# Attention over 1024 positions: the normalised outputs transposed by DMA as fp16 parts, and one third of a projection placed at step 10

## What was changed

The outputs are no longer transposed by TensorE in float32. ScalarE writes the high fp16 part of all of `on` to a new SBUF tile `onh` at step 3 (128x1024), VectorE the low part in two halves at steps 4 and 6, and SyncE issues one transposing transfer of 128x1024 fp16 for each part, at steps 4 and 7, straight into `oT`. The eight transpositions and the two evacuations from bank G1 that a pair had are gone. The first third (4 matmuls) of the first `y` half moves from step 22 to step 10: its table goes from (20, 21, 22) to (10, 20, 21).

```diff
+        onh = sb("onh", [P, 2, NT, P], F16)
-        OT_AT = (6, 14)
-        OT_HI_AT, OT_LO_AT = (9, 17), (11, 18)
-        Y_STEPS = ((20, 21, 22), (25, 26, 27))
+        ON_HI_AT, ON_LO_AT, OT_AT = 3, (4, 6), 7
+        Y_STEPS = ((10, 20, 21), (25, 26, 27))
...
+            def transpose_outputs(pair, part):
+                wait(sp, (on_hi, on_lo)[part], (1, HALVES)[part] * (pair + 1))
+                dst = oT[:, pair // PAIRS % 2, part, pair % PAIRS, :].rearrange("p (t n) -> p t n", n=P)
+                sp.dma_start_transpose(dst, onh[:, part, :, :].rearrange("p t n -> p (t n)")).then_inc(ot_placed, 16)
...
+                        if t in (ON_HI_AT + 1, OT_AT) and has_prev:
+                            transpose_outputs(PAIRS * b + p - 1, int(t == OT_AT))
...
-            def transpose_outputs(at, pair, half, bank):
-                wait(pe, o_evac, at(2 * HEADS, 4 * pair + 4))
-                for j in range(4):
-                    mm = nc.tensor.transpose(bank[:, j * P:(j + 1) * P], on[:, pair % 2, 4 * half + j, :],
-                                             ident32[:, :])
-                mm.then_inc(ot_mm, 1)
...
                             if part == 0 and i == 0:
-                                wait(pe, ot_ready, at(2 * PAIRS, 2 * p))
+                                wait(pe, y_evac, 2 * CT * (b - 1) + 2 * p)
+                                wait(pe, ot_placed, OT_PLACED * (PAIRS * b - 1))
                             elif part == 0:
                                 wait(pe, y_evac, 2 * CT * (b - 1) + 2 * p + 1)
+                            elif part == 1 and i == 0:
+                                wait(pe, ot_placed, OT_PLACED * PAIRS * b)
...
+            def outputs_hi(pair):
+                wait(act, o_evac, 4 * (pair + 1))
+                wait(act, ot_placed, OT_PLACED * pair)
+                nc.scalar.copy(onh[:, 0, :, :], on[:, pair % 2, :, :]).then_inc(on_hi, 1)
...
+            def outputs_lo(pair, half):
+                tiles = slice(4 * half, 4 * half + 4)
+                wait(dve, on_hi, pair + 1)
+                wait(dve, ot_placed, OT_PLACED * pair)
+                nc.vector.tensor_tensor(onh[:, 1, tiles, :], on[:, pair % 2, tiles, :], onh[:, 0, tiles, :],
+                                        ALU.subtract).then_inc(on_lo, 1)
```

More of the change, by code:

```diff
@@ L169, in groupnorm_attention @@
         o_rec, o_evac = sem("o_rec"), sem("o_evac")
-        ot_mm, ot_hi, ot_ready = sem("ot_mm"), sem("ot_hi"), sem("ot_ready")
+        on_hi, on_lo, ot_placed = sem("on_hi"), sem("on_lo"), sem("ot_placed")
+        OT_PLACED = 2 * 16
         y_mm, y_evac = sem("y_mm"), sem("y_evac")
@@ L330, in batch @@
                     has_next = not (last and p == PAIRS - 1)
+                    has_prev = not (first and p == 0)
                     for t in range(PSTEPS):
@@ L351, in _ @@
             at = counts(sp, BATCH)
+            for part in range(2):
+                transpose_outputs(PAIRS * BATCH - 1, part)
             for t in range(CT):
@@ L562, in batch @@
                             project_qk(at, p + 1, group, part, G[0], xpar=(b + (p + 1) // PAIRS) % 2)
[L563 to L570, removed]
                         for i, part in ((i, j) for i in range(2) for j in range(3) if Y_STEPS[i][j] == t):
@@ L613, in _ @@
             values(at, -1)
-            for half in range(HALVES):
-                if half == 0:
+            for i in range(2 * CT):
+                if i == 0:
                     pe.wait_ge(y_evac, 2 * CT * (BATCH - 1))
[L618 to L622, removed]
+                    pe.wait_ge(ot_placed, OT_PLACED * PAIRS * BATCH)
+                elif i > 1:
                     pe.wait_ge(y_evac, 2 * CT * (BATCH - 1) + i - 1)
@@ L647, in evac_v @@
                 nc.scalar.mul(dst, src, V_UNIT).then_inc(v_hi, 1)
-            def evac_ot(at, pair, half, bank, par):
-                wait(act, ot_mm, at(2 * PAIRS, 2 * pair + half + 1))
-                nc.scalar.copy(oT[:, par, 0, pair % PAIRS, half * BANK:(half + 1) * BANK], bank[:, :]).then_inc(ot_hi, 1)
+            def outputs_hi(pair):
+                wait(act, o_evac, 4 * (pair + 1))
+                wait(act, ot_placed, OT_PLACED * pair)
+                nc.scalar.copy(onh[:, 0, :, :], on[:, pair % 2, :, :]).then_inc(on_hi, 1)
             def x_hi(b, t):
@@ L729, in batch @@
                                 evac_qk(at, p + 1, group, G[0])
-                        if t in OT_HI_AT and has_prev:
-                            evac_ot(at, p - 1, OT_HI_AT.index(t), G[1], (b - (p == 0)) % 2)
+                        if t == ON_HI_AT and has_prev:
+                            outputs_hi(PAIRS * b + p - 1)
                         for i in range(2):
@@ L742, in _ @@
             at = counts(act, BATCH)
-            evac_ot(at, -1, 0, G[1], (BATCH - 1) % 2)
-            evac_ot(at, -1, 1, S[0], (BATCH - 1) % 2)
+            outputs_hi(PAIRS * BATCH - 1)
         @block.vector
@@ L877, in outputs @@
                 wait(dve, o_rec, at(2 * HEADS, n + 1))
-                wait(dve, ot_mm, at(2 * PAIRS, 2 * (head // 2) - 2))
+                wait(dve, on_hi, at(PAIRS, head // 2 - 1))
                 nc.vector.tensor_tensor(on[:, head // 2 % 2, 4 * half:4 * half + 4, hd * D:(hd + 1) * D], o[:, :, 0:D],
@@ L1045, in batch @@
                                 split_qk_lo(at, p + 1, group)
-                        if t in OT_LO_AT and has_prev:
-                            split_ot(at, p - 1, OT_LO_AT.index(t), G[1], (b - (p == 0)) % 2)
+                        if t in ON_LO_AT and has_prev:
+                            outputs_lo(PAIRS * b + p - 1, ON_LO_AT.index(t))
                         if t in Y_END_AT and not first:
@@ L1084, in _ @@
             outputs(at, -1, 1)
-            split_ot(at, -1, 0, G[1], (BATCH - 1) % 2)
-            split_ot(at, -1, 1, S[0], (BATCH - 1) % 2)
+            for half in range(HALVES):
+                outputs_lo(PAIRS * BATCH - 1, half)
             for i in range(2 * CT):
```

## What the kernel has to compute

```python
x_norm = group_norm32(x, gamma, beta)                       # 32 groups
qkv = jnp.einsum('oc,bchw->bohw', w_qkv, x_norm) + b_qkv[None, :, None, None]
q, k, v = jnp.split(qkv, 3, axis=1)                         # 8 heads, d = 64, n = 1024
attn = jnp.einsum('bhdn,bhdm->bhnm', q, k) * d ** (-0.5)
attn = jax.nn.softmax(attn, axis=-1)
out = jnp.einsum('bhnm,bhdm->bhdn', attn, v).reshape(b, c, h, w)
proj = jnp.einsum('oc,bchw->bohw', w_proj, out) + b_proj[None, :, None, None]
return x + proj
```

## The kernel as it stood

| | |
|---|---|
| time, median of 3 runs | 3711.53 us |
| the profiled execution: time, span | 3711.47 us, 3709.5 us |
| TensorE (PE) busy | 3565.8 us (96%) |
| VectorE (DVE) busy | 2505.0 us (68%) |
| ScalarE (ACT) busy | 2741.4 us (74%) |
| GpSimd (POOL) busy | 2515.5 us (68%) |
| DMA | 211.19 MB, mean 57 GB/s |
| chain that ended last | PE 89%, DVE 8%, POOL 2%, issue 1% |

### Its profile

The page is one execution under the profiler, slowest core; times in us unless marked ns, Lnnn a source line. Parts: engine busy times, 40 slices in busy tenths (PEclk is TensorE's granted clock), DMA queues, the critical chain, the costliest instruction groups (busy, mean ns, idle before and its releaser), DMA issues.

```text
span 3709.5 us, 103056 instructions
## 1 busy us (share of the span) xinstructions
PE 3565.8 (96%) x42320; PEld 2245.4 (61%) x42320; DVE 2505.0 (68%) x4436; ACT 2741.4 (74%) x4997; POOL 2515.5 (68%) x2108
## 2 busy tenths in 40 slices
PE   3899999999999999999999999999999999999998
PEld 2466666666666666666666666666666666666665
DVE  7776666766667676666666667676666666666664
ACT  4677777777777777777777777777777777777775
POOL 4466666766666666666666666666676676676675
PEclk7999999999999999999999999999999999999999
DMA  3111212112122121222222122121222212121121
GB/s 107 39 44 41 69 44 68 57 50 72 46 63 60 53 62 54 64 53 64 59 53 69 48 64 57 55 64 50 67 53 60 58 52 71 44 55 48 41 59 41
DMA packets 159190, 211.19 MB, mean 57 GB/s; under 512 B 34048, under 2 KB 132352, under 8 KB 158720
## 3 DMA queue, kind: packets, MB, share of 16 engines
q1 hardware_dynamic: 158720, 204.60, 19.8%
HBM read 69.74 MB, written 33.55 MB: 28 GB/s over the span
## 4 chain that ended last, share of the span: by engine, by line
PE 89%; DVE 8%; POOL 2%; issue 1%; SPq 0%; ACT 0%; DMA 0%; POOLq 0%; DVEq 0%; ACTq 0%
PE G L379 18%; PE M L404 11%; PE S L424 11%; PE S L425 11%; PE G L394 9%; PE G L466 9%; PE O L445 6%; PE O L443 6%; PE O L447 6%; DVE mx L850 3%; PE G L455 2%; POOL plo L1168 1%; DVE xh L823 1%; PE O L410 1%; DVE vb L837 1%
## 5 line engine op out<-in xcount | busy, mean ns | idle before, releaser
L1168 POOL TENSOR_TENSOR plo<-p,phi 128x512 f16<-128x512 f32 x2048 | 2457.1, 1213 | 1106.3 <-ACT p L723 1105.9
L850 DVE TENSOR_REDUCE mx<-M 128x1 f32<-128x512 f32 x2048 | 1406.6, 690 | 1083.4 <-PE M L404 1074.9
L723 ACT ACTIVATE phi<-S 128x512 f16<-128x512 f32 x2048 | 1230.1, 601 | 777.6 <-PE S L425 756.1
L723 ACT ACTIVATE p<-S 128x512 f32<-128x512 f32 x2048 | 1227.4, 599 | 0.0
L443 PE MATMUL O<-vb,phi 128*128 128x65 f16 x8192 | 963.5, 193 | 11.2 <-POOL plo L1168 11.2
L445 PE MATMUL O<-vb,phi 128*128 128x64 f16 x8192 | 968.2, 195 | 0.0
L447 PE MATMUL O<-vb,plo 128*128 128x65 f16 x8192 | 960.6, 192 | 0.0
L443 PEld LDWEIGHTS O<-vb,phi 128*128 128x128 f16 x8192 | 774.5, 97 | 262.2 <-POOL plo L1168 21.5
L445 PEld LDWEIGHTS O<-vb,phi 128*128 128x128 f16 x8192 | 766.6, 97 | 239.4 <-issue 1.9
L404 PE MATMUL M<-qk 128*128 128x512 f16 x2048 | 780.2, 381 | 9.1 <-DVE mx L850 4.7
L379 PE MATMUL G<-xh,wT 128*128 128x512 f16 x3072 | 777.3, 379 | 10.9 <-DVE xh L823 5.8
(11 more groups left out here) (108 smaller groups left out, 2009.2 us busy)
## 6 DMA issues: line engine op xcount, KB each, us to landing
qk<-qkhi SPq DMA_DIRECT2D x1024, 64.0 KB, 2.0
xin<-in_x_dram SPq DMA_DIRECT2D x64, 512.0 KB, 3.6
qk<-qklo SPq DMA_DIRECT2D x512, 64.0 KB, 2.0
yb<-in_x_dram SPq DMA_DIRECT2D x60, 512.0 KB, 4.2
out_dram<-yb SPq DMA_DIRECT2D x60, 512.0 KB, 2.9
qk<-mxs SPq DMA_DIRECT2D x256, 2.0 KB
oT<-in_L_conv_w_qkv_dram SPq DMA_DIRECT2D x12, 256.0 KB, 5.1
out_dram<-xin SPq DMA_DIRECT2D x4, 512.0 KB, 2.6
```

What stands on the lines that cost most here:

```text
L723: e = nc.scalar.activation(dst[:, s % RING, :], S[s % 2][:, :], ACT.Exp, bias=math.log(P_UNIT), scale=float(D) ** -0.5 / QK_UNIT ** 2)
L850: nc.vector.reduce_max(mx2[:, i % NT, i // NT:i // NT + 1], M[i % 2][:, :], AX.X).then_inc(reduced, 1)
L1168: nc.gpsimd.tensor_tensor(plo[:, s % RING, :], p32[:, s % RING, :], phi[:, s % RING, :], ALU.subtract).then_inc(plo_done, 1)
```

## On the chip

The edit saved 1.8% of the run time.

The changed kernel takes 3642.69 us (median of 4 runs, 3642.53 to 3643.22) where the kernel before takes 3711.24 us on the same chip (4 runs, 3706.77 to 3711.56): 68.6 us less, ratio 0.9818, 95% interval 0.9801 to 0.9835.

What follows compares the result with a forecast made beforehand. TensorE, 96% busy and holding 89% of the chain of waits, was taken to set the end. Terms of 59 + 37 - 20 - 5 = 71 us less gave 3640 us, range 3618 to 3695.

Steps and rivals of the forecast that it cites:

- Transpositions gone: TensorE, two groups of four transpositions per pair, 126 groups inside the steps: 0.47 us each leaves, about 59 us gained.
- The wait at step 10: TensorE idles 47.9 us for cast row maxima; four projection matmuls moved ahead of it in 60 pairs gain 36 to 40 us.
- The stall at step 16: With step 14 shorter by 0.47 us, scores must wait for the exponential: 0.3 us a pair, about 20 us lost.
- The end: Last pair: casts and two transfers ahead of the final projection have nothing to hide behind, about 5 us more.
- The transfers: Transposing transfers of 256 KB, parts needed 13 steps later: about 3 us each to land, hidden within the steps.
- The margin: SyncE's queue, from step 4 until scores need row maxima at step 14: some 18 us, about 8 us free per transfer.
- The other side that was named: Transposing transfer takes 10 us or more of SyncE's queue, row maxima about 4 us late: near 3900 us; chance of slower 0.13.

## Review

### Why the prediction was right, and where a size was off

The kernel became 68.6 us faster, 3711.24 to 3642.69 us; 3640 us was forecast, with a range of 3618 to 3695. The main cause is that TensorE, 96% busy and setting the end, lost work and idle time: the transpositions left its program, and the four matmuls moved to step 10 fill a wait for the row maxima. Against this stands a new stall at step 16. The sizes below are read from the timelines of both kernels, as the distance from the scores of one step to those of the next, in the 62 pairs between the first and the last, and checked by kernels that change one thing.

- **Transpositions gone, forecast 59 us.** Right: steps 6 and 14 are each 0.47 us shorter, 58 us in these pairs. The transfers and casts alone, with the projection left in its old place, brought 28 us (3682.43 us), which is the 58 us less 27 us of stall and 2 us of a longer end, to within 1 us.
- **The wait at step 10, forecast 37 us.** Right: moving the four matmuls from step 22 to 10 is worth 39.7 us (3682.43 to 3642.69 us), and TensorE's wait for the cast maxima falls from 47.7 to 11.8 us. Step 22 is 0.86 us shorter without a stall and step 10 only 0.20 us longer. This is the larger of the two parts of the change, though the diff gives it one line: net of its stall, taking the transpositions off TensorE brings only 28 us.
- **The stall at step 16, forecast 20 us.** The mechanism was right, the size too small: it is 27 us, 0.43 us a pair. The forecast let the scores start when the exponential ends, at about 1542.6 us, 0.3 us after they could. The exponential ends at 1542.65 us (1542.05 and 0.60 long), and the scores follow such an end by 0.05 us (1569.78 to 1569.83 us in the changed kernel): 1542.70 less 1542.28 is 0.42 us. With the four matmuls at step 14 instead of step 22 the kernel was 25.4 us faster (3657.07 against 3682.43 us), though it reached its first step 1.4 us later, and the idle row fell from 17.2 to 1.6 us. The idle time that a row shows is less than the loss, because the modelled end of the matmul before covers part of it. A kernel in which TensorE still transposes, with its second group at step 10 instead of 14, shows the same stall (17.4 us in 64) with no transposing transfer in it, so it comes from the short step 14. It ended at 3707.24 us beside 3710.29 us, no difference that can be told, as what it covered at step 10 it lost at step 16.
- **The end, forecast 5 us.** It is 2.2 us: 6.13 us instead of 3.92 us from the last normalised outputs to the first projection, as casts (1.05 us, then 1.29 us for two halves) and a transfer (3.14 us) replace eight transpositions and two evacuations. The transfer of the high part overlaps the low part's casts.
- **The transfers, forecast as free within the steps, about 3 us each.** They land in 3.2 us. With 56 of 64 pairs' transfers left out the kernel took 3634.25 us, 8.4 us less, of which 7.9 us lie at the end: the 32 steps of a pair take 54.76 us with and without them. Nor do the casts cost anything there: beside step 6, which lost its transpositions, steps 3 to 7 are as long as before. The Trainium skill, page "Advanced Engine Details and Errata", section "X-Bar Transpose (TRN2)", says that transposing DMAs are as fast as regular ones. The trace agrees (3.2 us for 256 KB, between 2.0 us for 64 KB and 4.3 us for 512 KB), though each is cut into 1056 packets.
- **The margin, forecast as about 8 us for each transfer.** This step missed. It took the time from step 4 to step 14 as free, and left out that SyncE spends 2.5 us on a group of four plain transfers and 1.2 us on a pair of them in the same stretch. With each transfer made twice and the second held until the first had landed, about 3 us more of the queue each, the row maxima came 3.6 us late in 62 pairs, 222 us of waits, and the kernel took 3946.88 us (another 66 us of it behind these waits, most of it with a lower clock). There the scores started 1.19 us after the queue had finished the maxima; in the changed kernel they start 2.95 us after it, so the maxima have about 1.8 us to spare. The other side that was named (near 3900 us if a transfer took 10 us or more of the queue) was thus much nearer: about 3 us more for each, some 4.5 us of the queue, was already past it. It did not come because a transfer takes only 1.32 us of the queue.

The terms as measured: 58 + 39 - 27 - 2 = 68 us, beside 68.6 us. The sum of the forecast, 71 us, was this near partly by luck: its stall was 7 us too small, and a gain 2 us larger at step 10 and an end 3 us cheaper made up for most of that.

### What to carry to other kernels

When work leaves the engine that sets the end, price the hole it leaves: a step that becomes shorter than the helper engines' chain gives part of it back (here 27 of 58 us), and filler put ahead of a known wait is free up to the length of that wait (here 0.67 of 0.86 us in each pair, 40 us in all). Read the loss from the distance of starts against an undisturbed step, not from the idle column, which showed 17 of 27 us. For transfers in one in-order queue, sum the issue times of all that stand ahead of the urgent one, not the landing times.

### What the runs showed of the hardware

A transposing SBUF to SBUF transfer of 128x1024 fp16 took 1.32 us of SyncE's queue and landed in 3.2 us. The Trainium skill, page "VectorE: DVE Perf Modes", section "The three transpose paths", gives 1309 ns for one 128x128 block by DMA and 390 ns by TensorE (bf16). Here eight blocks land in 3.2 us, and four float32 blocks hold a busy TensorE for 0.47 us, 0.12 us each; for a stream of blocks these measurements decide.

The granted clock fell to 1.2 GHz while TensorE stood still for 5.5 us, and was back at full in the second 4 us window after work resumed. The length of the wait alone does not tell: in the same kernel one wait of 3.76 us left the clock at 1.00, and behind another of 2.70 us it was 0.50. At the end of the changed kernel, where TensorE waits 6.4 us for the last transfer, the next twelve matmuls take 4.06 us with a granted clock that starts at 0.50; at 1.00 the same twelve take 2.59 us.
